# Products of fields: the first eight fields in lots of four, their weights loaded straight into blocks

**Trace summary.** The page is one execution under the profiler, slowest core; times in us unless marked ns, Lnnn a source line. Parts: engine busy times, 40 slices in busy tenths (PEclk is TensorE's granted clock), DMA queues, the critical chain, the costliest instruction groups (busy, mean ns, idle before and its releaser), DMA issues.

```text
span 391.8 us, 708 instructions
## 1 busy us (share of the span) xinstructions
PE 53.7 (14%) x174; PEld 35.2 (9%) x174; DVE 328.1 (84%) x67; ACT 17.1 (4%) x60; POOL 26.2 (7%) x14
## 2 busy tenths in 40 slices
PE   5512121221111200111012112021121000000000
PEld 4401010110100100110001001010010000000000
DVE  3999999999999998898989889898988989893000
ACT  2300000000000000000000000000000000000000
POOL 1896000000000000000000000000000000000000
DMA  8999999999989989899898999999999999999996
GB/s 311 410 429 429 450 418 450 470 406 441 470 376 466 460 388 465 388 465 459 388 465 389 465 453 394 465 459 394 459 394 459 459 394 459 394 459 459 394 465 273
DMA packets 6147, 167.36 MB, mean 427 GB/s; under 512 B 2176, under 2 KB 2176, under 8 KB 2816
## 3 DMA queue, kind: packets, MB, share of 16 engines
q1 hardware_dynamic: 5872, 167.29, 99.1%
q10 hardware_dynamic: 272, 0.03, 0.1%
HBM read 3.48 MB, written 163.84 MB: 427 GB/s over the span
## 4 chain that ended last, share of the span: by engine, by line
DMA 47%; DVE 29%; issue 11%; POOL 2%; PE 2%; ACT 0%; SPq 0%; DVEq 0%; POOLq 0%
DMA out_dram<-ring 46%; DVE ring L167 29%; POOL ring L141 2%; PE proj_ps L240 1%; DMA x_sb<-in_r_inputs_dram 1%; PE xT_ps L221 1%; PE xT_ps L224 0%; ACT proj_sb L197 0%; SPq L120 0%; DVEq L162 0%; POOLq L140 0%; SPq L122 0%
## 5 line engine op out<-in xcount | busy, mean ns | idle before, releaser
L167 DVE TENSOR_TENSOR ring<-x_sb,proj_ps 128x6400 f32<-128x6400 f32 (+3 forms) x66 | 327.4, 5023 | 28.0 <-DMA out_dram<-ring 22.7
L246 PE MATMUL proj_ps<-w_sb,xT 128*128 128x128 f32 (+1 forms) x100 | 37.3, 477 | 257.2 <-DVE ring L167 256.1
L246 PEld LDWEIGHTS proj_ps<-w_sb,xT 128*128 128x128 f32 (+1 forms) x100 | 25.2, 313 | 273.8 <-issue 271.1
L141 POOL TENSOR_TENSOR ring<-x_sb,proj_sb 128x1600 f32<-128x1600 f32 x7 | 24.8, 3577 | 8.9 <-ACT proj_sb L197 8.9
L189 ACT COPY xT<-xT_ps 128x128 f32<-128x128 f32 (+1 forms) x50 | 13.2, 265 | 277.2 <-PE xT_ps L224 277.2
L224 PE MATMUL xT_ps<-ident,x_sb 128*128 128x128 f32 (+1 forms) x50 | 21.3, 427 | 0.0
L224 PEld LDWEIGHTS xT_ps<-ident,x_sb 128*128 128x128 f32 (+1 forms) x50 | 11.1, 221 | 0.5
L240 PE MATMUL proj_ps<-w_first,xT_first 32*128 32x32 f32 x16 | 4.0, 400 | 0.0
L240 PEld LDWEIGHTS proj_ps<-w_first,xT_first 32*128 32x128 f32 x16 | 3.6, 320 | 1.0 <-issue 1.0
L221 PE MATMUL xT_ps<-ident,x_sb 128*32 128x128 f32 x8 | 2.0, 410 | 4.4 <-DMA x_sb<-in_r_inputs_dram 4.4
L150 DVE MEMSET w_sb<- 128x800 f32 x1 | 0.7, 725 | 1.0 <-PEq L276 1.0
(11 more groups left out here) (1 smaller groups left out, 0.1 us busy)
## 6 DMA issues: line engine op xcount, KB each, us to landing
out_dram<-ring SPq DMA_DIRECT2D x19, 7200.0 KB, 35.5
out_dram<-ring SPq DMA_DIRECT2D x1, 6400.0 KB, 22.3
out_dram<-ring SPq DMA_DIRECT2D x1, 5600.0 KB, 15.8
out_dram<-ring SPq DMA_DIRECT2D x3, 1600.0 KB, 5.6
out_dram<-ring SPq DMA_DIRECT2D x1, 4000.0 KB, 12.4
x_sb<-in_r_inputs_dram SPq DMA_DIRECT2D x3, 800.0 KB, 7.1
out_dram<-ring SPq DMA_DIRECT2D x1, 2400.0 KB, 7.1
x_sb<-in_r_inputs_dram SPq DMA_DIRECT2D x2, 400.0 KB, 3.8
```

Source lines behind the costliest of these rows:

```text
L141: nc.gpsimd.tensor_tensor(out=ring[:, f * ROW:(f + 1) * ROW].rearrange("p (j e) -> p j e", e=E), in0=x_sb[:, 0:ROW].rearrange("p (j e) -> ...
L167: nc.vector.tensor_tensor(out=ring[:, slot * ROW:(slot + fields) * ROW].rearrange("p (i j e) -> p i j e", i=fields, e=E), in0=x_sb[:, x_co ...
L246: last = nc.tensor.matmul(proj_ps[:, bank:bank + rows], xT[0:rows, (n % 2) * P:(n % 2 + 1) * P], w_sb[0:rows, f * E:f * E + rows], start=T ...
```

**Starting point.**

- median of 3 runs: 394.36 us (393.8 to 394.39)
- the profiled execution's own time: 393.61 us
- its span: 391.8 us
- DMA, mean over the span: 427 GB/s
- DVE busy (VectorE): 328.1 us, 84%
- PE busy (TensorE): 53.7 us, 14%
- POOL busy (GpSimd): 26.2 us, 7%
- ACT busy (ScalarE): 17.1 us, 4%
- granted TensorE clock: 1.00

**Computes.**

```python
r_inputs: (512, 50, 32) float32        # batch, field, embedding
bilinear_kernel: (50, 32, 32) float32

proj = jnp.einsum('bfe,feg->bfg', x, bilinear_kernel)
out = proj[:, :, None, :] * x[:, None, :, :]
return out.reshape(B, field_size * field_size, embedding_size)   # (512, 2500, 32)
```

**Change tried.** All lots have four fields (two at the end of a tile). The weights of fields 0 to 7 are loaded by four DMAs into their blocks, after a memset of that part; the separate buffers, the projections field by field and the later copies are gone. GpSimd takes the lots 1 and 4, which are the fields 4-7 and 16-19 (before 5-7 and 16-19). The first chunks are 2, 2, 2, 5, 7, 9 fields instead of 2, 2, 3, 5, 7, 8.

```diff
-LOTS = [1, 4, 3] + [4] * 10 + [2] + ([4] * 12 + [2]) * 3
-HEAD_LOTS = 3
-HEAD_FIELDS = sum(LOTS[:HEAD_LOTS])
+LOTS = ([4] * 12 + [2]) * 4
+
+FIRST_LOTS = 2
-CHUNKS = [2, 2, 3, 5, 7, 8] + [9] * 19 + [2]
-
-POOL_LOTS = [2, 5]
+CHUNKS = [2, 2, 2, 5, 7, 9] + [9] * 19 + [2]
+
+POOL_LOTS = [1, 4]
...
+    FIRST = FIRST_LOTS * GROUP
...
             @block.vector
             def _(dve):
-                nc.vector.memset(w_sb[:, 0:HEAD], 0.0).then_inc(w_zero, 1)
+                nc.vector.memset(w_sb[:, 0:FIRST * E], 0.0).then_inc(w_first_zero, 1)
+                nc.vector.memset(w_sb[:, FIRST * E:HEAD], 0.0).then_inc(w_zero, 1)
...
             @block.scalar
             def _(act):
-                act.dma_start(w_first_fields, w_rows[:, 0:HEAD_FIELDS, :]).then_inc(w_first_loaded, 16)
+                act.wait_ge(w_first_zero, 1)
+                for i in range(GROUP):
+                    act.dma_start(w_fields[i * E:(i + 1) * E, i:FIRST:GROUP, :],
+                                  w_rows[:, i:FIRST:GROUP, :]).then_inc(w_first_loaded, 16)
                 for n, (a, b) in enumerate(lots):
...
-                    if n == HEAD_LOTS:
-
-                        act.wait_ge(w_first_loaded, 16)
-                        act.wait_ge(w_zero, 2)
-                        for i in range(GROUP):
-                            nc.scalar.copy(w_fields[i * E:(i + 1) * E, i:HEAD_FIELDS:GROUP, :],
-                                           w_first_fields[:, i:HEAD_FIELDS:GROUP, :]).then_inc(w_copied, 1)
...
             @block.tensor
...
-                    if n < HEAD_LOTS:
-                        for i in range(b - a):
-                            last = nc.tensor.matmul(proj_ps[:, bank + i * E:bank + (i + 1) * E],
-                                                    xT_first[:, (a + i) * P:(a + i + 1) * P],
-                                                    w_first[:, (a + i) * E:(a + i + 1) * E], start=True, stop=True)
-                    else:
...
+                    nc.tensor.matmul(proj_ps[:, bank:bank + rows], xT[0:rows, (n % 2) * P:(n % 2 + 1) * P],
+                                     w_sb[0:rows, f * E:f * E + rows], start=True, stop=True).then_inc(projected, 1)
...
                 transpose(0)
-                pe.wait_ge(w_first_loaded, 16)
                 for n in range(len(lots)):
                     if n + 1 < len(lots):
                         transpose(n + 1)
-                    if n == HEAD_LOTS:
+                    if n == 0:
+                        pe.wait_ge(w_first_loaded, 16 * GROUP)
+                    if n == FIRST_LOTS:
                         for i in range(GROUP):
                             pe.wait_ge(w_loaded[i], 16)
-                    if lots[n][0] == F:
-                        pe.wait_ge(w_copied, GROUP)
                     project(n)
```

More of the change, by code:

```diff
@@ L70, in field_products_kernel @@
         w_sb = sb("w_sb", [P, ROW])
-        w_first = sb("w_first", [E, HEAD_FIELDS * E])
         ident = sb("ident", [P, P])
-        xT_first = sb("xT_first", [E, HEAD_FIELDS * P])
         xT = sb("xT", [P, 2 * P])
@@ L85, in field_products_kernel @@
         w_zero = sem("w_zero")
-        w_copied = sem("w_copied")
+        w_first_zero = sem("w_first_zero")
         w_loaded = [sem(f"w_loaded{i}") for i in range(GROUP)]
@@ L98, in field_products_kernel @@
         w_fields = w_sb[:, :].rearrange("e (f g) -> e f g", g=E)
-        w_first_fields = w_first[:, :].rearrange("e (f g) -> e f g", g=E)
         with nc.Block() as block:
@@ L111, in _ @@
                 for i in range(GROUP):
-                    sp.dma_start(w_fields[i * E:(i + 1) * E, HEAD_FIELDS + i:F:GROUP, :],
-                                  w_rows[:, HEAD_FIELDS + i:F:GROUP, :]).then_inc(w_loaded[i], 16)
+                    sp.dma_start(w_fields[i * E:(i + 1) * E, FIRST + i:F:GROUP, :],
+                                  w_rows[:, FIRST + i:F:GROUP, :]).then_inc(w_loaded[i], 16)
                 for c, (a, b) in enumerate(chunks):
@@ L180, in _ @@
                     act.wait_ge(transposed, n + 1)
-                    if n < HEAD_LOTS:
-                        nc.scalar.copy(xT_first[:, a * P:b * P],
-                                       xT_ps[0:E, half:half + (b - a) * P]).then_inc(xT_ready, 1)
-                    else:
[L185 to L190, removed]
+                    if n >= 2:
+                        act.wait_ge(projected, n - 1)
+                    rows = (b - a) * E
+                    nc.scalar.copy(xT[0:rows, (n % 2) * P:(n % 2 + 1) * P],
+                                   xT_ps[0:rows, half:half + P]).then_inc(xT_ready, 1)
                     if n - 1 in POOL_LOTS:
@@ L218, in transpose @@
                         pe.wait_ge(x_loaded[a // F], 16)
-                    if n < HEAD_LOTS:
-                        for i in range(b - a):
[L221 to L226, removed]
+                    nc.tensor.transpose(xT_ps[0:(b - a) * E, half:half + P], x_sb[:, a * E:b * E],
+                                        ident[:, :]).then_inc(transposed, 1)
                 def project(n):
@@ L237, in project @@
                         pe.wait_ge(filled, pieces_until[lots[n - BANKS][1]])
-                    if n < HEAD_LOTS:
-                        for i in range(b - a):
-                            last = nc.tensor.matmul(proj_ps[:, bank + i * E:bank + (i + 1) * E],
-                                                    xT_first[:, (a + i) * P:(a + i + 1) * P],
-                                                    w_first[:, (a + i) * E:(a + i + 1) * E], start=True, stop=True)
[L243 to L249, removed]
+                    rows = (b - a) * E
+                    f = a % F
+                    nc.tensor.matmul(proj_ps[:, bank:bank + rows], xT[0:rows, (n % 2) * P:(n % 2 + 1) * P],
+                                     w_sb[0:rows, f * E:f * E + rows], start=True, stop=True).then_inc(projected, 1)
                 pe.wait_ge(ident_ready, 1)
```

**Outcome.** The edit cost 0.87% of the run time.

The changed kernel takes 397.14 us (median of 4 runs, 397.08 to 397.64), the kernel before 394.08 us beside it (393.56 to 394.39): a ratio of 1.0087, 95% interval 1.0074 to 1.0099. The two medians alone give 1.0078: two of the four runs before took 394.36 and 394.39 us, while 26 later runs of the same kernel took 393.45 to 393.81. The spans of the profiled executions are 395.3 and 391.8 us, 3.5 us apart.

A forecast was written before the change was run, and what follows sets the result against it. The prediction took the DMA engines, 99.1% busy with one in-order queue, to bound the kernel. No gain from a full queue and a gap of about 0.5 us gave 394.8 us, 8 in 10 between 393.5 and 396.3.

The forecast's parts named there:

- What bounds the kernel: DMA engines, 99.1% busy with one queue in order; a change counts only if it runs dry, in the head.
- last landing near 6.2: In the head: the four loads of the first weights, issued at 1.3 to 2.7 us, land by about 6.2 us.
- The step after it: In the head: VectorE's first work near 7.0 us, two fields at about 1.7 us each, first store ready near 10.5.
- The slower way that was named: In the head: four small loads share engines with x, land only at 7.5 us, first store 1 us late, 396.3 us.
- The fourth store: Head: issued at 22.4 us against 22.51, lead down from 2.9 to about 1.1 us, gap 0.3 to 1 us.
- No gain to be had: Whole kernel: a full queue leaves nothing to gain; with a gap of about 0.5 us, 394.8 us.

The follow-up runs named there:

- x in halves: The changed kernel with each of the three later x tiles loaded by two DMAs of half a row per partition; 395.72 us, ratio 1.0055.
- the late load: The kernel before, its one load of the first weights issued only once the identity is ready, at 2.19 us; 400.71 us, ratio 1.0179.

**Why the prediction was wrong.**

The prediction was 394.8 us, with 393.5 to 396.3 as its range; the kernel takes 397.14.

**The main cause.** The first weights, one load of 32 KB at 0.73 us in the kernel before, became four of 8 KB, issued at 1.16 to 2.53 us, when the DMA engines are filling up with x. The last load landed at 9.35 us instead of 4.4, the first store went at 13.85 instead of 10.65, and the DMA engines, which bound the kernel, stood idle for 3 us meanwhile. Splitting the load in four in the old kernel, with nothing else changed, took 397.40 us against 393.58; the changed kernel with its weights brought by one early load and copied into place took 394.03, and 394.06 with this load behind the memset, at 1.16 us.

**How the delay arises: in part shown.** Held behind the first weights, the later tiles of x no longer delayed them: the same four issues landed by 5.7 us. The records of DMA packets (one for each row that an engine moves) show two parts. From 6.25 to 9 us, on each engine, about one small packet goes for one of x of 6400 B, which takes 0.245 us: 151 small records, 9.4 to an engine, 2.3 us. And in the 1.5 us before this only 27 go, until about the time when the first engine closes the second tile of x (6.26 us). The first part is counted; that a small load waits for the whole load of x ahead of it is read from such coincidences in the traces, and no run was made for it.

**What bounds the kernel: right.** The queue was said to be full and in order, and only a dry queue in the head to count. Beside the kernel before, whose span is 391.8 us, the spans follow the first store and one small gap: the changed kernel's store goes 3.20 us later, and with 0.26 of gap that is 3.5 us; with one load and copies it is 0.41 plus 0.27, 0.7 us. The kernel with x held back is the exception: its 3.0 us more of span are 2.3 us more of idle engines before 9 us, and the rest is not accounted for.

**The step that failed: "last landing near 6.2".** It took about the 3.7 us to landing of a load issued at 0.73 us for one whose issue it put at 2.7 (which by itself would give 6.4) and that went at 2.53. Measured: 6.82 us, a landing at 9.35. The time to landing depended on the traffic: with the later tiles of x held back, the same four loads landed 3.1 to 3.5 us after their issues, near what was assumed. The step after it was right: 4.3 us from landing to first store (6.2 to 10.5), and the trace has 4.5 (9.35 to 13.85). By the measured landing the store comes 3.2 us later than in the kernel before, and with the small gap at the fourth store (0.26 us) this is the measured loss of 3.5 us of span. The prediction was counted from 394.36 us, and the later runs of the kernel before took 393.45 to 393.81; by these the loss is larger still, 3.5 us.

**The slower way that was named: right in kind, too small.** That the four small loads share the engines with x and land only at 7.5 us gave 396.3 us and the upper bound. The kernel's own weights loads on the main queue took 7.1 to 8.2 us in the trace before; they stood behind x in one queue, but they could have warned that a landing near 9 is possible.

**The fourth store: right, and seen.** Predicted: issued at nearly the same time, with a lead of 1.1 us before the stores ahead run out, where the kernel before has 2.9, and a gap of 0.3 to 1 us. In the changed kernel with one load and copies, the fourth store was issued at 22.82 us and the third landed at 23.88 (15.68 + 8.2): the lead is 1.06 us. The packet records have the engines busy for only 0.73 of one microsecond there: a gap of 0.27 us. In the changed kernel itself it is 0.26. It doesn't come from the weights: the records show a gap of 0.2 to 0.3 us there in all four kernels with the new chunks in which x is not held back, wherever their weights land, and none in the old kernel with late weights. That it is the chunks, which hold six fields ahead of the fourth store instead of seven, is argued from this lead and was not run apart from GpSimd's share.

**No gain to be had: right as far as tried.** With early weights (one load, copied) the new lots, chunks and shares take 394.03 us against 393.58, ratio 1.0011 (1.0002 to 1.0021). The shorter head is real: from the landing of the first weights to the first store it takes 4.5 us, with the old one 6.2. But in the kernel before, the first packet of a store goes at 11.52 us and the last of the loads at 11.56, so a store issued sooner would only have queued. Early weights that land straight in their blocks were not tried.

**What to carry to other kernels.**

Issue a small load that others wait for before the large ones fill the DMA engines: here, issued 1.03 us later (2.19 instead of 1.16), it landed 6.6 us later. So splitting it is not free even where each part is tiny: the parts are issued one after another, 0.4 to 0.5 us apart, and the last ones come late. Take a time to landing from the profile only for the same moment and the same neighbours, and look at the order of issue on all queues before moving one. And look apart at what a change gives: here the head became 1.7 us shorter from landing to first store, and the late landing hid it.

**What was unexpected in the hardware.**

- One load of 32 KB took 3.7, 4.0 and 9.6 us to land, issued at 0.73, 1.16 and 2.19 us: a jump between the last two. In the records of DMA packets, those issued by 1.16 us send 169 to 189 of their 272 packets in one half microsecond, three to four for each packet of x; the late one sends one for one. Issued at 1.16 us, 2.0 us pass before the first packet, 1.4 until the last and 0.6 until the landing; issued at 2.19 us, 3.9, 5.1 and 0.6.
- The first packet of a small load often goes 0.005 to 0.006 us after the first engine closes a load of x (a record of 4 B marks that): 3.065 after 3.059 and 4.113 after 4.108 in the changed kernel, 5.277 after 5.271 with x in halves; 6.07 beside 6.08 with the late load. It looks as if a newcomer on another queue waited for a whole load on its engine. No run tested it.
- "Coalesce into one large transfer", the Trainium skill says of many small ones ("DMA: Bandwidth & Descriptors", Rules for kernel authors). The runs agree where the one is early (394.06 against 397.14 us); where it came late, one load was worse than four early ones (400.71 against 397.40).
- The granted clock of TensorE does not matter here: runs of the kernel before with a mean of 0.53 and of 1.00 have the same span, 391.8 us.
